# The middle of a decoder layer as one list of single results, its first nine in the self-attention's last steps

## The chip, the cores and the metric

One Trainium2 chip, one of its cores. The metric is the time on the device of one execution of the kernel, in microseconds (us), the median of three runs. Engines: TensorE (PE, matmuls), VectorE (DVE), ScalarE (ACT), GpSimd (POOL) and SyncE (SP), whose queue issues nearly all DMAs here.

## The reference, cut to what matters

A decoder layer on x [4, 512, 512] and a context y [4, 512, 256], all in 32-bit floats: a differential self-attention, a cross-attention whose last 16 context rows have weights and norms of their own, and a gated feed-forward part (1408 wide), each with a residual and a layer norm behind it.

```python
x = layernorm(x + self_attention(x) @ Wo.T)           # per head: attn1 - lam * attn2, an rms norm, gamma
q = ln((x @ Wq + bq).reshape(b, s1, 16, 32), qn_w, qn_b)            # norm over the 32 values of a head
k = ln(y[:, :-16] @ Wk + bk, kn_w, kn_b);  v = y[:, :-16] @ Wv + bv
k_dca = ln(y[:, -16:] @ Wkv_dca[:, :512] + bkv_dca[:512], kn_dca_w, kn_dca_b)
v_dca = y[:, -16:] @ Wkv_dca[:, 512:] + bkv_dca[512:]
ctx = softmax(q k.T * scale) v + softmax(q k_dca.T * scale) v_dca
x = layernorm(x + ctx @ Wo2 + bo)
x = layernorm(x + down(silu(gate(x)) * up(x)))
```

## The kernel before, in words

Every matmul of full precision is made as three matmuls of hi and lo parts (`products_of_parts`, L91). The kernel runs through self-attention (32 heads of 4 steps, steps 0 to 127 and a tail of 6, to about 662 us), the **middle** (about 654 to 887 us), the cross-attention (to about 1165 us) and the feed-forward part. `layer()` (from L1103) holds the self-attention and the middle, `back()` (L124 on) the rest, as one generator for each engine, so that its first steps can be run between those of the middle.

The middle makes, for each of the four batches, what the cross-attention reads. Its results each fill one bank of PSUM: "k" (4 tiles of keys, 12 matmuls each, 6 of them 496 wide and 6 of 16), "v" (5, values, 6 matmuls), "kvar" and "qvar" (4 each: one matmul of the squares with `head_mean`, for the variance of each head), "wo" (4, the self-attention's output product, 12 matmuls), "turn" (4, the transposes of the normalised rows x1), and "q" (4, 12 matmuls). For a batch the chain is: "wo"; on DVE the residual sum z and its moments (L2221 to L2226); on ACT the inverse deviation (L1961, L1964); on DVE x1 in four operations (L2237); on PE "turn" (L1734); hi part on ACT and lo part on DVE (L2243); "q"; centring on ACT, its square; "qvar"; on ACT a logarithm and an exponential (L1921, L1923) for the inverse root; on DVE the product with it (L2113); on ACT the affine part (L1930 to L1935); then the upper part by a cast on DVE (L2120), the lower on POOL (L2014), and SP stores both to memory. Keys go the same way from "k" on.

The order is written out by hand: `MID` is a list of groups (kind, batch), and every engine's program runs through it. Within "kvar" and "qvar" the norm of one tile follows that of the one before directly, on all engines. The first three keys' tiles are issued in step 130 of the self-attention (L1780 on). DVE splits the context's and the attention's lo parts (L2085, L2198).

`AHEAD` says how many scores ("S") of the cross-attention PE issues behind which result: one each behind three "wo" tiles of the last batch, three each behind the eight tiles of q 2 and q 3. A score (L520) reads a stack of queries and keys that SP copies back from memory with `gather(hb)` (L311), six DMAs for a head; DVE marks the keys and reads the score (L929). SP takes `gather(0)` and `gather(1)` behind the values of the last batch, `load_v(0)` and `gather(2)` behind its turnings, the rest behind qvar 2. The first transposed score (L543) starts the cross-attention proper.

Of the kernel before, what the change touches and what calls it, by code (L numbers as in the profile page):

```python
# [29 lines left out]
ALU = mybir.AluOpType  # L30
# [88 lines left out]
def back(nc, t, scratch, ps_s, ps_t, ps_o, ident, ones, m_hi, m_lo, masks, sem, middle):  # L119
# [191 lines left out]
    def sync(sp):  # L311
        def gather(h):
            batch, hb = divmod(h, NHB)
            if h >= SLOTS:

                sp.wait_ge(*slot_ready.at(slot_at["T", TT * (h - SLOTS) + TT - 1, 1] + 1))
            else:

                middle["made"](sp, (("v", B - 1, TT), ("v", B - 1, TT), ("wo", B - 1, TT - 1), ("q", B - 1, EC - 1))[h])
                middle["heads_stored"](sp, batch, hb)  # L320
# [15 lines left out]
        def load_v(batch):  # L336
            if batch >= 2:
                product(sp, "d", NHB * (batch - 1) - 1)
            else:
                middle["made"](sp, ("q", B - 2 + batch, EC - 1))  # L340
# [349 lines left out]
    def scalar(act):  # L690
        def exponentials(st, pair):
            i = slot_at["T", st, pair]
            act.wait_ge(*slot_ready.at(i + 1))
            if st >= PB and pair == 0:
# [6 lines left out]
                else:  # L701
                    act.wait_ge(*added.at(4 * h + (2 if c < 2 else 4)))
            act.activation(probs[:, st % PB, 2 * pair:2 * pair + 2, :], ps_t[i % 2][:, :, :], ACT.Exp, scale=SCALE  # L703
# [71 lines left out]
        for key in plan:  # L775
# [4 lines left out]
            elif key[0] == "step":  # L780
                h, c = divmod(key[1], TT)
                if c == 0 and 0 <= h - 3 < FC:
# [46 lines left out]
    def gpsimd(pool):  # L829
# [37 lines left out]
        for key in plan:  # L867
# [5 lines left out]
            elif key[0] == "step":  # L873
                for k in SPLIT_AT.get(key[1] - TT * (NH - 3), ()):
                    lower_wo(k)
                for batch in range(B - 1):
                    for k in SPLIT_AT.get(key[1] - TT * (NH - 2 + batch), ()):
                        lower_o(batch, k)
                if STEPS - TT <= key[1] < STEPS:
# [31 lines left out]
    def vector(dve):  # L911
# [108 lines left out]
        def mark_keys(slot):  # L1020
            if slot == 0:
                dve.wait_ge(*rows_in.at(DMA))
            middle["made"](dve, (("v", B - 1, TT), ("v", B - 1, TT), ("wo", B - 1, TT - 1), ("q", B - 1, EC - 1))[slot])
# [3 lines left out]
        MARKED = {4: 0, 7: 1, 19: 2, NLEAD - 1: 3}  # L1027
        for n, key in enumerate(plan):
# [13 lines left out]
            elif key[0] == "step":  # L1042
                h, c = divmod(key[1], TT)
                if c == 3 and 0 <= h - 5 < len(UP):
# [52 lines left out]
def layer(nc, t, scratch):  # L1097
# [54 lines left out]
    bv = place(nc, "m_bv", [2, E], 132 * KB)  # L1152
# [12 lines left out]
    DEPTH, SQ, RING = 7, 6, 3  # L1165
    y_hi = place(nc, "m_y_hi", [2, EC, S], 0, F32R)
    y_lo = place(nc, "m_y_lo", [2, EC, S], 16 * KB, F32R)
    a_raw = place(nc, "m_a_raw", [2, EC, S], 32 * KB)
    head_parts = place(nc, "m_parts", [RING, 2, S], 48 * KB)
    v_raw = place(nc, "m_v", [2, E], 60 * KB)  # L1170
    c_hi = place(nc, "m_c_hi", [2, CC, S], 140 * KB, F32R)
    c_lo = place(nc, "m_c_lo", [2, CC, S], 148 * KB, F32R)
    c_raw = place(nc, "m_c_raw", [CC, S], 156 * KB)
    squared_heads = place(nc, "m_squares", [SQ, S], 160 * KB)
    x_rows = place(nc, "m_x_in", [2, TT, E], 172 * KB)
# [1149 lines left out]
```

## Time and profile before

| | |
|---|---|
| median of three runs | 1469.73 us (1468.92 to 1470.92) |
| the profiled execution | 1471.3 us, its span 1469.5 us |
| PE busy | 1332.6 us (91% of the span), mean granted clock 0.968 |
| PE weight loads busy | 776.2 us (53%) |
| DVE busy | 990.5 us (67%) |
| ACT busy | 783.4 us (53%) |
| POOL busy | 713.5 us (49%) |
| the chain that ended last | PE 36%, issue 29%, DVE 13%, POOL 11%, ACT 7%, DMA 3% |

A share of the span is an average over stages with different limits; "issue" is time in which the engine waited for nothing that the profile shows. What is lost in a stage is read from its own windows and waits.

### The profile page before, as it was taken

Reading aid. Unit: us, or ns where it says so; the run is one execution under the profiler, and the core shown is the slowest. Engines: PE = TensorE matmul, PEld = TensorE weight load, DVE = VectorE, ACT = ScalarE, POOL = GpSimd, SP = SyncE. Lnnn points to the kernel's source line nnn. Section 1 sums busy time; section 2 is a strip of 40 time slices with the busy share of each in tenths; the row PEclk is TensorE's granted clock in tenths of the full one; section 3 lists DMA queues with packets and bytes.
Section 4 is the critical chain, followed back from the end, with each engine's and each line's share of the span. In section 5 each row is a group of like instructions: output and inputs, shape, how many; then the busy total and the mean of one; then the engine's idle time right before and its main releaser. Section 6 shows DMA issues by size and latency. Waiting matters only on the chain.

```text
span 1469.5 us, 20034 instructions
## 1 busy us (share of the span) xinstructions
PE 1332.6 (91%) x6891; PEld 776.2 (53%) x6891; DVE 990.5 (67%) x1582; ACT 783.4 (53%) x1035; POOL 713.5 (49%) x365
## 2 busy tenths in 40 slices
PE   8999988888888888889989778999998999999996
PEld 6777433333333333337767554444443478888885
DVE  7666677877778777745675768888887285444343
ACT  4221466667666666665676365677765523232331
POOL 4333366676776766651121115655666966601011
PEclk9999799999999999999999898999999999999998
DMA  7463212323222221132563646778774337010100
GB/s 275 173 244 130 79 51 66 84 81 87 68 75 79 59 70 55 59 135 103 193 226 147 186 138 183 191 221 248 213 224 143 125 132 292 1 58 0 58 29 29
DMA packets 95277, 184.08 MB, mean 125 GB/s; under 512 B 15300, under 2 KB 17732, under 8 KB 94664
## 3 DMA queue, kind: packets, MB, share of 16 engines
q1 hardware_dynamic: 95176, 182.77, 39.4%
q8 instruction: 59, 0.97, 0.3%
q14 instruction: 42, 0.34, 0.1%
HBM read 113.24 MB, written 68.42 MB: 124 GB/s over the span
## 4 chain that ended last, share of the span: by engine, by line
PE 36%; issue 29%; DVE 13%; POOL 11%; ACT 7%; DMA 3%; SPq 0%; POOLq 0%; ACTq 0%; DVEq 0%
PE self_ps_o L1688 7%; PE self_ps_s L1640 6%; DVE self_neg_max L2098 6%; PE self_ps_t L91 5%; POOL cross_partial L841 4%; PE self_ps_s L91 4%; PE self_ps_t L1663 3%; PE self_ps_t L1673 2%; ACT self_probs L1856 2%; PE self_ps_t L1677 2%; PE self_ps_o L549 1%; PE self_ps_o L91 1%; POOL cross_out L848 1%; PE self_ps_t L1766 1%; POOL f_down_lo L899 1%
## 5 line engine op out<-in xcount | busy, mean ns | idle before, releaser
L2098 DVE TENSOR_REDUCE self_neg_max<-self_ps_s 128x1 f32<-128x512 f32 x512 | 322.9, 683 | 114.4 <-PE self_ps_s L1640 114.3
L1856 ACT ACTIVATE self_probs<-self_ps_t 128x1024 f32<-128x1024 f32 x256 | 248.5, 1022 | 110.0 <-PE self_ps_t L1663 107.2
L2000 POOL TENSOR_TENSOR self_partial<-self_probs 128x1024 f32<-128x1024 f32 x64 | 156.8, 2469 | 158.2 <-ACT self_probs L1856 158.2
L1640 PE MATMUL self_ps_s<-self_k_stack,self_q_stack 48*128 48x512 f32 x512 | 175.8, 445 | 37.1 <-DVE self_neg_max L2098 30.2
L929 DVE TENSOR_REDUCE cross_minima<-self_ps_s 128x32 f32<-128x512 f32 x256 | 162.5, 681 | 22.1 <-PE self_ps_s L520 16.6
L1688 PE MATMUL self_ps_o<-self_probs,self_v 128*32 128x512 f32 x1024 | 140.7, 622 | 24.3 <-DVE self_first L2128 12.6
L2000 POOL TENSOR_TENSOR self_partial<-self_partial,self_probs 128x1024 f32<-128x1024 f32 x64 | 157.4, 2480 | 3.3 <-ACT self_probs L1856 2.2
L703 ACT ACTIVATE cross_probs<-self_ps_t 128x1024 f32<-128x1024 f32 x128 | 125.6, 1021 | 50.9 <-PE self_ps_t L543 48.9
L1640 PEld LDWEIGHTS self_ps_s<-self_k_stack,self_q_stack 48*128 48x128 f32 x512 | 77.4, 193 | 123.4 <-DVE self_neg_max L2098 112.7
L91 PE MATMUL self_ps_t<-f_y_hi,f_up_hi 128*128 128x512 f32 x352 | 137.4, 390 | 0.5 <-DVE f_y_lo L995 0.5
L91 PE MATMUL self_ps_t<-f_y_lo,f_up_hi 128*128 128x512 f32 x352 | 137.0, 389 | 0.0
L2014 POOL TENSOR_TENSOR m_parts<-m_centred,m_parts 128x512 fp32r<-128x512 f32 x32 | 42.1, 1317 | 192.2 <-DVE m_parts L2120 192.2
L1663 PE MATMUL self_ps_t<-self_q_stack,self_k_stack 50*128 50x512 f32 x512 | 129.6, 456 | 0.4 <-ACT self_probs L1856 0.3
L841 POOL TENSOR_TENSOR cross_partial<-cross_probs 128x1024 f32<-128x1024 f32 x32 | 75.7, 2385 | 96.7 <-ACT cross_probs L703 96.7
L1663 PEld LDWEIGHTS self_ps_t<-self_q_stack,self_k_stack 50*128 50x128 f32 x512 | 59.2, 193 | 90.5 <-issue 55.8
L520 PE MATMUL self_ps_s<-cross_k_stack,cross_q_stack 96*128 96x512 f32 x256 | 94.6, 435 | 11.4 <-DVE cross_minima L929 11.4
L909 POOL TENSOR_TENSOR f_x<-f_scaled,f_x 128x512 f32<-128x512 f32 x16 | 20.2, 1288 | 174.6 <-DVE f_scaled L1003 174.4
L1081 DVE SCALAR_TENSOR_TENSOR f_hidden<-self_ps_t,f_s_up,f_silu 128x512 f32<-128x512 f32 x44 | 33.0, 750 | 95.1 <-PE self_ps_t L91 94.7
L543 PE MATMUL self_ps_t<-cross_q_stack,cross_k_stack 100*128 100x512 f32 x256 | 81.9, 422 | 0.2 <-ACT cross_probs L703 0.2
L841 POOL TENSOR_TENSOR cross_partial<-cross_partial,cross_probs 128x1024 f32<-128x1024 f32 x32 | 76.6, 2394 | 0.0
L91 PEld LDWEIGHTS self_ps_t<-f_y_hi,f_up_hi 128*128 128x128 f32 x352 | 66.1, 188 | 15.3 <-DVE f_y_lo L995 1.2
L91 PEld LDWEIGHTS self_ps_t<-f_y_lo,f_up_hi 128*128 128x128 f32 x352 | 66.1, 188 | 13.6
(287 smaller groups left out, 2665.3 us busy)
## 6 DMA issues: line engine op xcount, KB each, us to landing
self_q_stack<-scratch_q SPq DMA_DIRECT2D x192, 64.0 KB, 2.2
self_k_stack<-scratch_k SPq DMA_DIRECT2D x192, 64.0 KB, 2.2
cross_q_stack<-scratch_cq SPq DMA_DIRECT2D x48, 256.0 KB, 5.0
cross_k_stack<-scratch_ck SPq DMA_DIRECT2D x48, 256.0 KB, 6.9
scratch_q<-parts SPq DMA_DIRECT2D x8, 1024.0 KB, 4.0
scratch_k<-parts SPq DMA_DIRECT2D x8, 1024.0 KB, 4.0
scratch_ck<-m_parts SPq DMA_DIRECT2D x16, 512.0 KB, 2.8
scratch_cq<-m_parts SPq DMA_DIRECT2D x16, 512.0 KB, 2.8
```

What stands on the lines that cost most here:

```text
L91: mm = pe.matmul(out, stationary[i], moving[j], start=first and n == 0, stop=last and n == len(terms) - 1)
L520: pe.matmul(tile[:, :], q_stack[0:STACK, h % SLOTS, u, n * P:(n + 1) * P], k_stack[0:STACK, h % SLOTS, u, :], start=True, stop=True).then_ ...
L543: mm = pe.matmul(ps_t[i % 2][:, j, :], k_stack[0:ROWS, h % SLOTS, 2 * pair + j, c * P:(c + 1) * P], q_stack[0:ROWS, h % SLOTS, 2 * pair + ...
L703: act.activation(probs[:, st % PB, 2 * pair:2 * pair + 2, :], ps_t[i % 2][:, :, :], ACT.Exp, scale=SCALE).then_inc(slot_read.sem, 1)
L841: pool.tensor_tensor(total, former if c == 1 else total, probs[:, st % PB, 2 * pair:2 * pair + 2, :], ALU.add).then_inc(added.sem, 1)
L929: dve.tensor_reduce(minima[:, col, :], tile[:, :].rearrange("p (g k) -> p g k", k=DCA), AX_X, ALU.max, negate=True).then_inc(scores_read.s ...
L1640: pe.matmul(bank[:, :], q_stack[rows, h % SLOTS, pair, n * P:(n + 1) * P], k_stack[rows, h % SLOTS, pair, :], start=True, stop=True).then_ ...
L1663: mm = pe.matmul(slot[:, g, :], k_stack[rows, h % SLOTS, pair, c * P:(c + 1) * P], q_stack[rows, h % SLOTS, pair, :], start=True, stop=True)
L1688: mm = pe.matmul(ps_o[HW * u:HW * (u + 1), :], v[:, batch, c, head * HW:(head + 1) * HW], probs[:, (TT * h + c) % PB, u, :], start=c == 0, ...
L1856: act.activation(probs[:, st % PB, 2 * pair:2 * pair + 2, :], slot[:, :, :], ACT.Exp, scale=SCALE).then_inc(turn_read, 1)
L2000: pool.tensor_tensor(total, former if c == 1 else total, probs[:, st % PB, heads, :], ALU.add).then_inc(added, 1)
L2098: dve.tensor_reduce(neg_max[:, h % 2, col:col + 1], bank[:, :], AX_X, ALU.max, negate=True).then_inc(scores_read, 1)
```

## The change

The middle becomes one list of single results, and each engine runs through that list. The norm of a head's tile has an entry of its own (`knorm`, `qnorm`: affine part, upper part, lower part, store), which stands behind later products and turnings. The first nine results, v 0 to 4 and k 0 to 3 of batch 0, are made one in each of the steps 122 to 130. The context of batches 0 and 1 is loaded at head 22 and split at steps 104 to 110, by ACT and POOL; the masked bias rows of the values are made once at step 112, so that a masked value is one DVE operation. Keys are centred on DVE, from PSUM; the product with the inverse root goes to POOL, as do the lo parts of context and attention. There are eight buffers each of centred tiles and squares, four of values and of parts. The last batch's query norms (`LAST`) are done in steps 0 to 4 of the cross-attention. The scores ahead and the steps of SP's generator (`NEXT`) stand at other results.

```diff
-        MID = (("c", 0), ("k", 0), ("c", 1), ("a", 0), ("v", 0), ("wo", 0), ("kvar", 0), ("x1", 0), ("k", 1), ("a", 1),
-               ("turn", 0), ("kvar", 1), ("c", 2), ("q", 0), ("wo", 1), ("v", 1), ("qvar", 0), ("x1", 1), ("c", 3),
-               ("k", 2), ("a", 2), ("turn", 1), ("kvar", 2), ("wo", 2), ("q", 1), ("v", 2), ("qvar", 1), ("x1", 2),
-               ("k", 3), ("v", 3), ("a", 3), ("turn", 2), ("kvar", 3), ("wo", 3), ("x1", 3), ("q", 2), ("turn", 3),
-               ("qvar", 2), ("q", 3), ("qvar", 3))
+        MID = (
+            some("v", 0) + some("k", 0) + some("k", 1) + some("a", 0) + some("kvar", 0) + some("v", 1, 0, 2) +
+            some("wo", 0) + some("knorm", 0) + some("kvar", 1) + some("x1", 0) + some("v", 1, 2, 3) + some("turn", 0) +
+            some("a", 1) + some("v", 1, 3) + some("knorm", 1) + some("q", 0) + some("c", 2) +
+            some("wo", 1) + some("k", 2, 0, 2) + some("x1", 1) + some("k", 2, 2) + some("qvar", 0) + some("turn", 1) +
+            some("qnorm", 0) + some("a", 2) + some("kvar", 2) + some("q", 1) +
+            some("wo", 2) + some("knorm", 2) + some("v", 2, 0, 2) + some("x1", 2) + some("v", 2, 2, 3) + some("qvar", 1) +
+            some("turn", 2) + some("qnorm", 1) + some("a", 3) + some("v", 2, 3) + some("q", 2) + some("c", 3) +
+            some("wo", 3) + some("k", 3, 0, 2) + some("x1", 3) + some("k", 3, 2) + some("qvar", 2) + some("turn", 3) +
+            some("qnorm", 2) + some("kvar", 3) + some("q", 3) + some("knorm", 3) + some("v", 3, 0, 2) + some("qvar", 3) +
+            some("v", 3, 2))
+        LAST = some("qnorm", B - 1)
...
+        PRE, PRE_FROM = 2 * EC + 1, STEPS - 6
+        early = {PRE_FROM + n: key for n, key in enumerate(mid_keys[:PRE])}
+        split_in = {TT * 26 + 2 * n: ("c", n // CC, n % CC) for n in range(2 * CC)}
...
-        AHEAD = {("wo", B - 1, n): 1 for n in range(1, TT)}
-        AHEAD |= {(m, batch, j): 3 for m, batch in (("q", B - 2), ("q", B - 1)) for j in range(EC)}
+        for m, start, end, count in (("turn", 0, 4, 1), ("kvar", 0, 4, 1), ("q", 0, 4, 3), ("v", 0, 2, 1), ("qvar", 0, 4, 1),
+                                     ("v", 2, 5, 1)):
+            AHEAD |= {key: count for key in some(m, B - 1, start, end)}
...
+        def last_norms(act, st):
+            if st < EC:
+                apply_affine(act, ("q", B - 1, st), affine_last)
+        def last_uppers(dve, st):
+            if 1 <= st <= EC:
+                upper_head(dve, ("q", B - 1, st - 1))
+        def last_lowers(pool, st):
+            if 1 <= st <= EC:
+                lower_head(pool, ("q", B - 1, st - 1))
...
         gather(0)
+        yield
         gather(1)
-        yield
         load_v(0)
-        gather(2)
         yield
         bias(0)
         yield
+        gather(2)
+        bias(1)
         gather(3)
+        middle["store_last"](sp)
         load_v(1)
-        bias(1)
...
-                    if h == 26:
+                    if h == 22:
                         load_bv()
                         load_c(0)
+                        load_c(1)
...
+                NEXT = [("x1", 1, 0), ("k", B - 1, EC - 1), ("qnorm", B - 2, EC - 1), ("v", B - 1, 1)]
-                    if (m, batch) in (("turn", 1), ("v", B - 1), ("turn", B - 1), ("qvar", B - 2)):
+                    if key in NEXT:
                         next(ahead)
...
+                    if st in early:
+                        middle(*early[st])
                     for key in pvs[st]:
...
-                        for key in mid_keys[:NS]:
-                            middle(*key)
...
+                    elif m in ("kvar", "qvar"):
+                        i = heads_at[m[0], batch, j]
+                        pool.wait_ge(scale_done, i + 1)
+                        pool.tensor_tensor(head_tile(i), head_tile(i), squares_tile(i), ALU.mult).then_inc(scaled_done, 1)
...
+                def centre_keys(batch, j):
+                    dve.tensor_scalar(tile[:, 0:MAIN], bank[:, 0:MAIN], bias3[:, 1, j:j + 1], None, ALU.add)
+                    dve.tensor_scalar(tile[:, MAIN:S], bank[:, MAIN:S], bias3[:, 2, j:j + 1], None, ALU.add
+                                      ).then_inc(keys_centred, 1)
...
+                    if st == TT * 28:
+                        dve.tensor_scalar(bv[:, 1, :], bv[:, 0, :], masks[:, 0:1], None, ALU.mult)
+                        dve.tensor_scalar(bv[:, 2, :], bv[:, 2, :], masks[:, 1:2], None, ALU.mult).then_inc(bv_set, 1)
```

## Rows read from the trace of the kernel before

**Rows 1.** Waits of PE, 640 to 890 us: total us, times, longest.
```profile
PE self_ps_s L520 <- DVE cross_minima L929: 8.2, 3, 7.3
PE self_ps_t L91 <- ACT m_squares L1921: 8.2, 1, 8.2
...
PE self_ps_t L1734 <- DVE m_x_in L2237: 2.6, 1, 2.6
```

**Rows 2.** Windows: us, busy (count) of PE, PEld, DVE, ACT, POOL; clock, DMA, GB/s.
```profile
632.90:662.32 29.42, 24.36 (x165) 10.42 (x161) 10.33 (x8) 17.70 (x23) 16.87 (x7) 1.00 0.53 181
662.32:833.40 171.08, 152.88 (x663) 118.51 (x664) 105.41 (x172) 102.67 (x193) 31.97 (x24) 0.95 0.51 175
...
819.10:824.90 5.80, 5.80 (x14) 4.54 (x15) 1.45 (x2) 2.67 (x5) 2.46 (x2) 0.50 1.07 230
...
833.40:886.76 53.36, 40.40 (x158) 29.36 (x157) 39.60 (x65) 28.50 (x46) 10.08 (x8) 0.90 0.43 138
...
886.20:896.60 10.40, 9.38 (x20) 6.22 (x21) 8.84 (x16) 3.98 (x4) 1.75 (x2) 0.50 1.02 265
```

**Rows 3.** Timeline of PE: start and length in us, line, out<-in, shapes.
```profile
654.38 0.49 PE L91 MATMUL self_ps_s<-m_c_hi,w_hi 128*128 128x496 f32 x1
...
656.41 0.47 PE L91 MATMUL self_ps_s<-m_c_hi,w_hi 128*128 128x496 f32 x1
...
681.12 0.39 PE L91 MATMUL self_ps_t<-w_hi,m_y_hi 128*128 128x512 f32 x1
...
683.84 0.39 PE L91 MATMUL self_ps_t<-w_hi,m_y_hi 128*128 128x512 f32 x1
...
847.48 0.86 PE L520 MATMUL self_ps_s<-cross_k_stack,cross_q_stack 96*128 96x512 f32 x3
848.18 0.60 PE L1734 MATMUL self_ps_t<-self_ident,m_x_in 128*128 128x128 f32 x4
...
849.93 1.88 PE L1743 MATMUL self_ps_t<-m_squares,self_head_mean 128*128 128x512 f32 x4
851.65 1.02 PE L1743 MATMUL self_ps_o<-m_squares,self_head_mean 128*128 128x512 f32 x2
```

**Rows 4.** Timeline of PE, ACT, DVE and POOL, batch 0 from "wo" to turning.
```profile
686.56 1.88 PE L1743 MATMUL self_ps_t<-m_squares,self_head_mean 128*128 128x512 f32 x4
...
687.62 0.69 ACT L1921 ACTIVATE m_squares<-self_ps_t,m_eps 128x512 f32<-128x512 f32 x1 [15.03 <-PE self_ps_t L1743]
...
688.87 0.67 ACT L1921 ACTIVATE m_squares<-self_ps_t,m_eps 128x512 f32<-128x512 f32 x1
...
688.21 0.18 DVE L2226 BATCH_NORM_AGGREGATE m_moments<-m_stats 128x2 f32<-128x6 f32 x1
...
696.99 0.84 DVE L2120 CAST m_parts<-m_centred 128x512 fp32r<-128x512 f32 x1 [0.82 <-ACT m_centred L1932]
697.75 2.85 DVE L2237 TENSOR_SCALAR m_x_in<-m_a_raw,m_moments,m_rstd 128x512 f32<-128x512 f32 x4
...
697.91 1.50 POOL L2014 TENSOR_TENSOR m_parts<-m_centred,m_parts 128x512 fp32r<-128x512 f32 x1 [0.36 <-DVE m_parts L2120]
```

**Rows 5.** The same timeline beside POOL, one tile's durations (min/median/max, ns), and costliest groups.
```profile
634.82 5.59 POOL L2000 TENSOR_TENSOR self_partial<-self_partial,self_probs 128x1024 f32<-128x1024 f32 x2
...
635.32 5.63 DVE L2085 TENSOR_TENSOR m_c_lo<-m_c_raw,m_c_hi 128x512 fp32r<-128x512 f32 x2
...
835.82 1.92 DVE L2237 TENSOR_SCALAR m_x_in<-m_a_raw,m_moments,m_rstd 128x512 f32<-128x512 f32 x4
...
L2120 DVE CAST m_parts<-m_centred x32: 412/422/1109, 691.2 to 884.4; 128x512 fp32r<-128x512 f32 x32
...
L2014 POOL TENSOR_TENSOR m_parts<-m_centred,m_parts 128x512 fp32r<-128x512 f32 x32 | 42.1, 1317 | 192.2 <-DVE m_parts L2120 192.2
```

**Rows 6.** SP's queue, then DMA issues: KB each, median us to landing.
```profile
901.03 1.27 SPq L323 DMA_DIRECT2D cross_q_stack<-scratch_cq  x3
...
cross_k_stack<-scratch_ck SPq DMA_DIRECT2D x3, 256.0 KB, 6.0
```

More of the change, by code:

```diff
@@ L781, in scalar @@
                 h, c = divmod(key[1], TT)
+                middle["last_norms"](act, key[1])
                 if c == 0 and 0 <= h - 3 < FC:
@@ L878, in gpsimd @@
                         lower_o(batch, k)
+                middle["last_lowers"](pool, key[1])
                 if STEPS - TT <= key[1] < STEPS:
@@ L1043, in vector @@
                 h, c = divmod(key[1], TT)
+                middle["last_uppers"](dve, key[1])
                 if c == 3 and 0 <= h - 5 < len(UP):
@@ L1284, in piece_of @@
             return t[m][rows, :]
-        MID = (("c", 0), ("k", 0), ("c", 1), ("a", 0), ("v", 0), ("wo", 0), ("kvar", 0), ("x1", 0), ("k", 1), ("a", 1),
[3 rows of a table removed]
-               ("qvar", 2), ("q", 3), ("qvar", 3))
-        COUNT = {"k": EC, "v": TT + 1, "kvar": EC, "wo": TT, "turn": EC, "q": EC, "qvar": EC}
-        mid_keys = [(m, batch, j) for m, batch in MID for j in range(COUNT.get(m, 0))]
+        USED_UP = ("wo", "xwk", "xwq", "xwv")
+        place_of = {key: EC * USED_UP.index(key[0][:3]) + n for m in USED_UP
+                    for n, key in enumerate(p for p in PIECES3 if p[0][:3] == m)}
@@ new lines, in layer, with some @@
+        COUNT = {"c": CC, "a": EC, "k": EC, "v": TT + 1, "kvar": EC, "knorm": EC, "wo": TT, "x1": 1, "turn": EC, "q": EC,
+                 "qvar": EC, "qnorm": EC}
+        def some(m, batch, start=0, end=None):
+            return [(m, batch, j) for j in range(COUNT[m])][start:end]
+        MID = (
[9 more added lines that the diff above has]
+            some("v", 3, 2))
@@ new lines, in upper_head, with lower_head @@
+        def upper_head(dve, key):
+            i = heads_at[key]
+            dve.wait_ge(normed_done, i + 1)
+            former = max((n for n in range(i) if PARTS_AT[n] == PARTS_AT[i]), default=None)
+            if former is not None:
+                parts_stored(dve, former)
+            dve.tensor_copy(head_parts[PARTS_AT[i]][:, 0, :].bitcast(F32R), head_tile(i)).then_inc(head_hi, 1)
+        def lower_head(pool, key):
+            i = heads_at[key]
+            pool.wait_ge(head_hi, i + 1)
+            parts = head_parts[PARTS_AT[i]]
+            pool.tensor_tensor(parts[:, 1, :].bitcast(F32R), head_tile(i), parts[:, 0, :], ALU.subtract).then_inc(head_lo, 1)
@@ L1966, in _ @@
                     elif m == "turn":
[L1967 to L1970 removed]
+                        mid_ready(act, key)
+                        act.activation(y_hi[slot][:, j, :], mid_tile(key), ACT.Copy).then_inc(y_hi_done, 1)
                 cross_scalar(act)
@@ new lines, in _ @@
+                    if key in early.values():
+                        continue
+                    if m == "v":
+                        add_bias(batch, j)
+                    elif m == "k":
+                        centre_keys(batch, j)
+                    elif m == "wo":
+                        if j == 0:
+                            dve.wait_ge(x_rows_in[slot], DMA * (batch // 2 + 1))
+                        i = TT * batch + j
+                        mid_ready(dve, key)
+                        z = x_rows[slot][:, j, :]
+                        dve.tensor_tensor(z, mid_tile(key), z, ALU.add).then_inc(z_done, 1)
+                        dve.wait_ge(z_done, i + 1)
+                        dve.bn_stats(stats[:, slot, j, :], z).then_inc(stats_done, 1)
+                        dve.wait_ge(stats_done, i + 1)
+                        dve.bn_aggr(moments[:, slot, j, :], stats[:, slot, j, :]).then_inc(moments_done, 1)
```

493 lines of the change are left out of this document (244 added, 249 removed).

## The prediction

> **What bounds the kernel now.** I read the page first: TensorE (PE) is busy for 91% of the span, yet "issue" and the other engines hold much of the chain that ended last, so the question is where PE stands still. Then the waits of PE between the last steps of the self-attention and the start of the cross-attention [rows 1]; the reader is to see two large ones, 8.2 us ahead of a result of the middle and 7.3 us just ahead of the cross-attention, and that a wait for one turning is only 2.6. Then the windows of the three stretches in which the edits lie [rows 2]: A, the tail of the self-attention (29.42 us, PE busy 24.36); B, the middle up to the end of the last "wo" product (171.08, busy 152.88); C, from there to the first transposed score of the cross-attention (53.36, busy 40.40). Then the prices of PE's results, as distances of starts in the timeline [rows 3]: 2.03 us for a key result (656.41 − 654.38), 2.72 for a "wo" or query result of twelve matmuls (683.84 − 681.12), half of it, 1.36, for a value result of six; 0.23 for one score (0.70 for three, to 848.18), 0.44 for a turned tile (1.75 for four), 0.86 for a variance (1.72 for two). Last the way from "wo" to the turning in the batch whose turning did wait [rows 4].
>
> By these prices B holds 12 or 13 key, 20 value, 16 "wo", 12 turned, 8 query and 24 variance results: about 144 us, so 27 of its 171 are lost (waits, and matmuls at the lower clock). C holds about 38 of work and loses 15.3.
>
> **The change, part by part.** The profiled run took 1471.3 us (span 1469.5 and 1.8 around it), 1.6 above the median of 1469.73; I make the sum on the profiled run and take 1.6 off at the end.
>
> *A, nine results early.* Five values and four keys go into the last nine steps, where before three keys stood. The six more take 5 × 1.36 + 2.03 = 8.8 us. The stretch has 29.42 − 24.36 = 5.06 us in which PE does nothing [rows 2]. If they fill it, A ends 3.7 us later with 8.8 us of later work done: a gain of 5.1. If they find no gap, it is 0. I take 5.1, as the operands (split 12 steps earlier) wait for nothing there. What they lay on the Vector engine (DVE) is nine reads of PSUM, in steps where it did 10.33 of 29.42 us: nothing. The context's lo parts leave DVE, where two stood at 2.8 each beside two adds of GpSimd (POOL) [rows 5]; the two masked bias rows put about as much back at another step: nothing, at most 1.2.
>
> *B, keys' centring to DVE, scaling and lo parts to POOL, norms behind the products.* ACT loses the centring of the keys, POOL gains 32 products of two SBUF operands at 1.3 (the price of its lo parts [rows 5]). Work on PE: 8 keys, 10 values, 12 variances, 16 "wo", 12 turned, 12 queries, 8 query variances, 129 us. What decides is whether each turning is covered. Before, the last moments of batch 0 are there at 688.39, x1 ends at 700.60, 14.0 after the last "wo" product gave way to a variance at 686.56 [rows 4]; PE had results for 11.4 of these and waited 2.6.
> After, between "wo" and x1 DVE has the four upper parts of the normalised keys, each followed by a lower part on POOL. For two engines at once there are these rows: an upper part of 0.41 alone took up to 1.11, and 0.84 where a POOL operation ran beside it; the four operations of x1 took 1.92 alone and 2.85 with one POOL operation in their time [rows 4, 5]; the context's two lo parts took 2.8 each, the length of the two POOL adds beside them [rows 5]. So a POOL operation beside costs a DVE operation between nothing and its own length of 1.3. After the change four lower parts and four scalings stand on POOL back to back just then, a state that only the lo-part rows show, so I take nearly the whole length.
> Turning 0, counted from the last product: moments at 1.8; four uppers alternating with lowers, to about 7; ACT does the four variances of batch 1 first, at 1.25 each (688.87 − 687.62 [rows 4]), and has the inverse deviation at 6.4, before the uppers end; then x1 alternates with the scalings, 4 × (0.48 + 1.1), to 13.2. PE's cover is 3.44 (variances) and 1.36 (a value): it waits 8.4. Turning 2: the same with two value sums ahead of x1, done at 14.5, cover 3 × 1.36 + 3.44 = 7.5: it waits 7.0. Turnings 1 and 3 have keys and variances of 11.6 between: covered. A wait of such a length is followed by slow matmuls: after the one of 8.2 the granted clock was 0.50 for 5.8 us, after the one of 7.3 for 10.4 [rows 1, 2]; half is lost, 2.9 and, a little less, 2.5. With 1.5 of small waits B loses 8.4 + 7.0 + 5.4 + 1.5 = 22.3 instead of 27: a gain of 4.6. The ends: 0.9 instead of 1.1 or 1.3 of each POOL operation makes it 8; none, 21 (the rival below).
>
> The Trainium skill, "SBUF — State Buffer", section "Who interferes with whom", says that VectorE and GpSimd share a port pair as an exclusive lock for a whole instruction, taken by VectorE's copies, casts and tensor_scalar in a fast mode and by operations with two SBUF inputs, and not by those that read PSUM. By it the uppers and x1 alternate with POOL in full, which gives the time above or 1 to 2 us more; the row of x1 beside one POOL operation gave 0.93.
>
> *C, the last batch.* Work: 4 keys, qvar 2, 4 turned, kvar 3, 4 queries, 5 values, qvar 3 and 29 scores, 44.7 us. The first score now stands behind turned tile 0 of the last batch. It needs the stack copies of head 0, gather(0), which SP issues behind the store of x1 of the last batch. That store waits for x1, which ends some 12 us after "wo". Three copies take 1.27 us to issue, six 2.5, and the key stack's land 6.0 after their issue [rows 6]: 8.3 with a little overlap. PE has tile 0 and the rest of qvar 2 to do meanwhile, so it waits 7.0 us. All that is behind PE's queue waits too: the other tiles, the queries, and the lo parts that DVE reads from them. A further 3.3 where DVE's read of a score stands behind uppers of queries 2, 0.4 for gather(1), 3.6 behind the uppers of keys 3; and the lower clock after the wait, 5.7 (the 10.4 of [rows 2] halved, and a short one). Loss 20.4 instead of 15.3: 5.1 worse. Below: no more loss than before (0). Above: copies that share the queues with the middle's loads, +6 (another landing).
>
> *D, the start of the cross-attention.* gather(2) is issued only after the store of the last value result, the last of the list (before: at the turning of the last batch, tens of us earlier). The first score of head 2 comes 2 to 3 us after the first transposed score; value sum, store and 8.3 for the copies put it at about 10: 6.8 us of wait. The uppers of the last queries, moved into the cross-attention's steps 0 to 4, lie on DVE and POOL ahead of the reads there: +2 (bounds 0 and 4 × (0.41 + 1.3) = 6.8). Before, these first 10.4 us ran at half clock [rows 2], with DVE busy for 8.84 of them: up to 1.6 could come back, and the new wait brings a slow stretch of its own; I set these against each other. Worse by 8.8. If a score waits out of the critical chain, it is 2.
>
> *Sum:* 1471.3 − 5.1 − 4.6 + 5.1 + 8.8 = 1475.5; less 1.6: 1473.9, rounded **1474**.
>
> **The rivals.**
> *POOL hardly hinders DVE (faster).* Then the uppers end 4 × 0.41 behind the moments, and x1 takes 1.92 to 2.85 from the time of the inverse deviation. For it: the row with one POOL operation [rows 4]; against it: the two lo parts [rows 5]. It decides from the point at which x1 of batch 2 ends within its cover of 7.5 us after "wo". Turning 0 waits 4.2 less, turning 2 7.0 less, the clock costs 2.5 less, the score behind the uppers 2.5 less: 1474 − 16.2 = 1458.
> *The stack copies land later (slower still).* Three gathers are now waited for, each beside loads and stores of the middle, in windows with a DMA share of 0.51 and 0.43 [rows 2]. Half a landing more for each, 3 × 3 = 9: 1483. Against it: the row of 6.0 is from a time with such traffic.
> *The early results find no room.* The tail's idle PE lies in waits of under 1 us for ACT's exponentials, and a value of 1.36 put in one pushes the next step. Then A gains nothing: 1479.
>
> **How the numbers follow.** A measurement of this kernel can tell about 0.2% (2.9 us) from no change, so "same" is 1466.8 to 1472.7. The forecast case has 0.45, its own range 1466 to 1481; of it 0.01 lies below, 0.14 in "same", 0.30 above. POOL hardly hindering: 0.28, its range 1452 to 1467, 0.27 faster and 0.01 same. Late copies 0.14, all slower. No room 0.13, 0.12 slower and 0.01 same. Together faster 0.28, same 0.16, slower 0.56. Cases of both signs hold most of the chance, so the range reaches over both: the first rival's middle less 2 (its slower half stays in) and 4 above the late copies: 1456 to 1487.
>
> **What would show it.** In the profile after: A right if the last head mean of the self-attention starts about 4 us later and nine results lie ahead of it. B right if PE waits for x1 ahead of turnings 0 and 2 by about 8 and 7 us and not ahead of 1 and 3, with uppers of over 1 us beside POOL; wrong if these waits are under 3. C right if the first score waits about 7 us for a DMA of the stacks, and the first transposed score starts at about 882; D right if a score of head 2 waits again, some 3 us on, and no later head does. The prediction is wrong most easily in the two waits for copies: if SP reaches them earlier than I walk it, 10 us of the loss go and the change is faster.

## The result, and the profile after

The changed kernel takes 1482.93 us (median of 4 runs, 1478.96 to 1484.06), the one before 1470.08 in the same sitting: a ratio of 1.0087, interval 1.0066 to 1.0108. It is slower by 12.9 us; the forecast was 1474, its range 1456 to 1487. Measured again with three of the experiments, the ratio was 1.0072 (1.0047 to 1.0097); where an experiment is compared with the changed kernel from another set, I use the middle of the two, 1.008. In the experiments' sets a kernel's times spread over 6 to 20 us, so only ratios to the kernel before, run in turns, are compared; by the intervals such a difference has an uncertainty of 3 to 5 us. The profile of e3_gather0 fell in a slow execution with a lower clock, and only its waits are read.

The profiled execution (1482.0 us, span 1479.8) in windows of the same stretches as [rows 2]: A, the tail from the same matmuls on, B to the last "wo" product, in it the matmuls behind the waits for turnings 0 and 2, and C to the first transposed score. Columns as there.

```profile
631.68:667.91 36.23, 33.80 (x206) 17.48 (x202) 11.69 (x19) 17.81 (x23) 16.57 (x7) 1.00 0.34 116
667.91:812.55 144.64, 132.63 (x580) 104.85 (x581) 78.56 (x117) 83.55 (x147) 79.09 (x60) 0.96 0.47 166
705.40:712.00 6.60, 6.54 (x29) 6.00 (x30) 4.03 (x6) 4.65 (x9) 2.70 (x3) 0.69 0.55 201
784.60:791.00 6.40, 6.38 (x29) 5.90 (x30) 4.32 (x7) 4.54 (x8) 1.90 (x2) 0.73 0.56 207
812.55:879.85 67.30, 52.38 (x199) 37.26 (x197) 40.80 (x69) 32.62 (x55) 26.55 (x20) 0.87 0.53 161
```

With the work that was moved between them (8.8 us more in A, 15.5 less in B, 6.7 more in C, all by [rows 3]), the stretches compare with the prediction so:

| stretch | forecast | measured | how | again (e0_after) |
|---|---|---|---|---|
| ahead of A | 0 | −1.2 | 631.68 − 632.90 | +3.2 |
| A, tail | −5.1 | −2.0 | 36.23 − 29.42 − 8.8 | −2.0 |
| B, to the last "wo" | −4.6 | −10.9 | 144.64 − 171.08 + 15.5 | −1.5 |
| C, to the first transposed score | +5.1 | +7.2 | 67.30 − 53.36 − 6.7 | +7.3 |
| D, from there to the end | +8.8 | +17.2 | (1479.8 − 879.85) − (1469.5 − 886.76) | +13.4 |
| sum | +4.2 | +10.3 | 1479.8 − 1469.5 | +20.4 |

The last column is the second profile of the changed kernel, taken with the experiments. A and C come out alike in both; B differs by 9.5 us, all of it a stretch at half clock (the last section), and D by 3.8. There is only one profile of the kernel before, so how much of B's gain lasts stays open. In the first profile the middle reaches the first transposed score 6.9 us earlier than before, and D takes it all back and 10 us more. The waits of PE, 640 to 910 us (total, times, longest), beside [rows 1]:

```profile
PE self_ps_s L520 <- DMA cross_k_stack<-scratch_ck: 16.6, 3, 8.5
PE self_ps_t L1849 <- DVE m_x_rows L2331: 12.0, 2, 7.3
PE self_ps_s L520 <- DVE cross_minima L933: 7.0, 4, 3.0
```

The wait for a DMA of the stacks, absent in [rows 1], is now the largest, and x1 (`m_x_rows`) follows. The two long waits of [rows 1] are gone. One more lies behind this window, at 924.85, for the bias rows that SP copies into the query stack. Here is the start of the cross-attention, SP's queue and then PE (start, length, line; in brackets the wait and what ended it):

```profile
880.04 1.33 SPq L322 DMA_DIRECT2D cross_q_stack<-scratch_cq  x3
...
897.01 10.88 SPq L1454 DMA_DIRECT2D scratch_cq<-m_parts  x4
908.13 0.75 SPq L341 DMA_DIRECT2D cross_v<-scratch_cv  x1
...
912.07 1.27 SPq L322 DMA_DIRECT2D cross_q_stack<-scratch_cq  x3
...
914.80 0.51 SPq L330 DMA_DIRECT2D cross_q_stack<-self_m_hi  x1
...
879.85 0.70 PE L543 MATMUL self_ps_t<-cross_q_stack,cross_k_stack 100*128 100x512 f32 x2 [0.35 <-DVE m_v L2207]
...
888.93 1.19 PE L520 MATMUL self_ps_s<-cross_k_stack,cross_q_stack 96*128 96x512 f32 x2 [7.13 <-DMA cross_k_stack<-scratch_ck]
...
924.85 0.80 PE L543 MATMUL self_ps_t<-cross_q_stack,cross_k_stack 100*128 100x512 f32 x1 [4.57 <-DMA cross_q_stack<-self_m_lo]
```

gather(2) begins at 880.04, behind the last value's store, and head 2's first score waits 7.13. Then SP stands for 11 us in the four stores of the last queries, whose lower parts POOL makes between its sums, to 907.89; the value loads, the wait for all stores (to 912.07) and gather(4) follow, and the bias rows of head 2 go out only at 914.80. The first transposed score of head 2 waits 4.57 for them.

### The profile page after: what moved, and what is told of

Same layout as the page of the kernel before. It is cut to its first block, busy times and chain, and to the rows that moved or that the text cites. A ratio compares the mean times of both kernels' runs of the same rounds, so it can differ in the third digit from the quotient of the medians.

```text
span 1479.8 us, 20007 instructions
## 1 busy us (share of the span) xinstructions
PE 1334.7 (90%) x6891; PEld 777.8 (53%) x6891; DVE 973.4 (66%) x1553; ACT 771.7 (52%) x1003; POOL 787.0 (53%) x421
## 4 chain that ended last, share of the span: by engine, by line
PE 39%; issue 30%; DVE 12%; POOL 11%; ACT 3%; DMA 3%; SPq 1%; POOLq 0%; ACTq 0%; DVEq 0%
PE self_ps_o L1804 8%; PE self_ps_t L91 7%; PE self_ps_s L1756 6%; DVE self_neg_max L2220 6%; PE self_ps_s L91 4%; POOL cross_partial L844 4%; PE self_ps_t L1779 3%; PE self_ps_t L1789 2%; ACT self_probs L1971 2%; PE self_ps_t L1793 2%; PE self_ps_o L91 2%; DMA cross_k_stack<-scratch_ck 1%; POOL cross_out L851 1%; PE self_ps_t L1881 1%; POOL f_down_lo L903 1%
## 5 line engine op out<-in xcount | busy, mean ns | idle before, releaser
L520 PE MATMUL self_ps_s<-cross_k_stack,cross_q_stack 96*128 96x512 f32 x256 | 101.2, 455 | 26.7 <-DMA cross_k_stack<-scratch_ck 16.6
L913 POOL TENSOR_TENSOR f_x<-f_scaled,f_x 128x512 f32<-128x512 f32 x16 | 20.2, 1288 | 175.0 <-DVE f_scaled L1007 174.8
L520 PEld LDWEIGHTS self_ps_s<-cross_k_stack,cross_q_stack 96*128 96x128 f32 x256 | 48.9, 200 | 65.8 <-DVE cross_minima L933 40.7
L2066 POOL TENSOR_TENSOR rotated<-rope_products 128x512 f32<-128x512 f32 x16 | 26.2, 1640 | 90.6 <-DVE rope_products L2148 90.4
```

The source lines that it names most:

```text
L520: pe.matmul(tile[:, :], q_stack[0:STACK, h % SLOTS, u, n * P:(n + 1) * P], k_stack[0:STACK, h % SLOTS, u, :], start=True, stop=True).then_ ...
```

## The experiments

The first set undoes or moves one thing each.

**e1_gather2 and e5_gather2b: the copies of head 2 earlier.** In SP's generator, e1 behind gather(1), e5 one step later, behind the stores of batch 3's keys:

```diff
         gather(1)
         load_v(0)
+        gather(2)          # e1
         yield
+        gather(2)          # e5, a step of its own: ("knorm", 3, 3) in NEXT
+        yield
         bias(0)
         yield
-        gather(2)
         bias(1)
```

> Only the place of gather(2) in SP's queue is moved: from behind the store of the last value to directly behind gather(1) and load_v(0), where it waits for the last query product and nothing else. Theory (head 2's first scores wait for copies that SP issues too late, 7.13 us in the trace of the changed kernel): that wait goes, the scores at half clock behind it go with it, and the time falls by 6 to 9 us from 1482.9, to 1474 to 1477. Rival (the start of the cross-attention is held by the bias rows of head 2 and by the last queries' uppers anyway): the wait goes and the 4.57 us wait for a bias row grows by as much, less than 2 us gained, 1481 or more.

Measured: 1.0076 (1.0059 to 1.0093), nothing gained. The 7.13 us wait is gone, and another is there. First DVE in the changed kernel, then SP, DVE and PE of e1:

```profile
868.18 0.43 DVE L1474 CAST m_parts<-m_centred 128x512 fp32r<-128x512 f32 x1 [2.27 <-DMA scratch_ck<-m_parts]
```

```profile
864.77 1.27 SPq L322 DMA_DIRECT2D cross_q_stack<-scratch_cq  x3
866.09 1.38 SPq L322 DMA_DIRECT2D cross_k_stack<-scratch_ck  x3
868.97 8.95 SPq L1454 DMA_DIRECT2D scratch_ck<-m_parts  x4
...
875.76 0.43 DVE L1474 CAST m_parts<-m_centred 128x512 fp32r<-128x512 f32 x1 [6.20 <-DMA scratch_ck<-m_parts]
...
877.44 0.80 PE L520 MATMUL self_ps_s<-cross_k_stack,cross_q_stack 96*128 96x512 f32 x1 [6.94 <-DVE cross_minima L933]
```

The key and query tiles of the last batch share three buffers of parts. The fourth upper part of batch 3's keys needs the first one's store, which now lands behind six copies of 256 KB: DVE waits 6.20 for it (2.27 in the changed kernel), and the score whose bank DVE has yet to read waits 6.94 instead of 3.00. Neither the theory nor the rival had this.

> gather(2) alone is moved again, this time to directly behind the stores of batch 3's keys. Theory (late copies cost the start of the cross-attention; the first place failed because the copies held back the stores that the fourth upper part waits for): no wait for a DMA at head 2's first score, the wait of the score behind the keys' uppers stays at 3 us and does not grow to 6.9, first transposed score within 1 us of the changed kernel's place, 5 to 8 us faster than the changed kernel: ratio to it 0.995 to 0.997. Rival (head 2's scores are held by DVE or by the bias rows whatever the copies do): the wait for the bias rows grows by what the other loses, less than 2 us gained.

Measured: 1.0060 (1.0034 to 1.0085) where the changed kernel in the same set had 1.0072: 1.8 us, inside the noise. From the first transposed score of head 0 to that of head 1 it took 17.9 us instead of 21.8, so the copies did cost 4 there. But the bias rows of head 0 now stand behind gather(2), and the first transposed score waits for them:

```profile
892.56 0.74 PE L544 MATMUL self_ps_t<-cross_q_stack,cross_k_stack 100*128 100x512 f32 x2 [3.31 <-DMA cross_q_stack<-self_m_lo]
```

**e2_bias2: the bias rows of head 2 ahead of the value loads.**

```diff
         middle["store_last"](sp)
+        bias(2)
+        middle["heads_stored"](sp, 1, 0)
+        gather(SLOTS)
         load_v(1)
         middle["all_stored"](sp)
         for h in range(NH):
-            if h + SLOTS < NH:
+            if 0 < h and h + SLOTS < NH:
                 gather(h + SLOTS)
...
-            if h + 2 < NH:
+            if 0 < h and h + 2 < NH:
                 bias(h + 2)
```

> Only SP's order behind the last queries' stores is changed: the bias rows of head 2 and gather(4) come ahead of load_v(1) and of the wait for all stores. Theory (the wait of 4.57 us ahead of head 2's first transposed score is SP's: it stands at stores, value loads and gather(4) when the bias rows are ready): the rows are issued about 4 us earlier, the wait falls below 1 us, the slow stretch behind it goes: 4 to 7 us faster than 1482.9, 1476 to 1479. Rival (the rows are issued as soon as the maxima of head 2 are there, because head 2's scores are late): the wait stays, 1482 to 1484.

Measured: 1.0037 (1.0022 to 1.0053), 6 us faster (3 to 10 by the intervals). SP of e2, then PE at the first transposed score of head 2, which has no wait in brackets any more:

```profile
903.66 10.88 SPq L1457 DMA_DIRECT2D scratch_cq<-m_parts  x4
917.39 0.51 SPq L330 DMA_DIRECT2D cross_q_stack<-self_m_hi  x1
...
926.84 0.74 PE L546 MATMUL self_ps_t<-cross_q_stack,cross_k_stack 100*128 100x512 f32 x2
```

From the first transposed score of head 1 to that of head 2 it took 16.9 us; in the changed kernel 23.2, in the kernel before 16.2. The theory stands for the wait: counted from the first transposed score, SP issues the rows at 30.8 us, the changed kernel at 35.0, and the four stores are ahead of them in both. What held them were the value loads, the wait for all stores and gather(4).

That is not all of the 6 us by which head 1 is shorter. In e7 and e8, below, the rows go out in the same order and are not waited for at head 2, and head 1 still takes 20.2 to 21.6 us. There one upper part of the last queries, a cast of 0.41 by itself, takes 2.3 to 4.6 us on DVE; in e2 that cast took 0.79.

**e3_gather0: the copies of head 0 behind the last "wo" product.**

```diff
-NEXT = [("x1", 1, 0), ("k", B - 1, EC - 1), ("qnorm", B - 2, EC - 1), ("v", B - 1, 1)]
+NEXT = [("x1", 1, 0), ("wo", B - 1, TT - 1), ("qnorm", B - 2, EC - 1), ("v", B - 1, 1)]
```

> Only gather(0) is moved in SP's queue: from behind the store of x1 of the last batch to behind the last wo product. Theory (the first score waits 8.55 us only because its copies are issued late): it finds its copies landed, the wait and the slow matmuls behind it go, 9 to 12 us faster than 1482.9: 1471 to 1474. Rival (the middle's last part is held by the chain from the turning over the queries to DVE's reads): the wait comes back at the scores behind turned tiles, queries or gather(1), under 4 us gained, 1479 or more.

Measured: 1.0029 (1.0009 to 1.0049), 7.5 us faster (4 to 11 by the intervals), short of the 9 expected. In the changed kernel the copies begin at 821.15, right behind the store of x1, and the score at 833.15 waits 8.55:

```profile
820.66 0.37 SPq L1586 DMA_DIRECT2D scratch_x<-m_x_rows  x1
821.15 2.68 SPq L322 DMA_DIRECT2D cross_q_stack<-scratch_cq  x3
824.19 1.29 SPq L322 DMA_DIRECT2D cross_k_stack<-scratch_ck  x3
...
833.15 0.77 PE L520 MATMUL self_ps_s<-cross_k_stack,cross_q_stack 96*128 96x512 f32 x1 [8.55 <-DMA cross_k_stack<-scratch_ck]
```

In e3 that score waits 2.60 us, and for ACT, whose logarithm of batch 2's query variances has yet to free a bank:

```profile
847.51 0.50 PE L520 MATMUL self_ps_s<-cross_k_stack,cross_q_stack 96*128 96x512 f32 x1 [2.60 <-ACT m_squares L2038]
```

**e4_norms: the key norms of batches 0 and 2 behind x1.**

```diff
-some("wo", 0) + some("knorm", 0) + some("kvar", 1) + some("x1", 0) + some("v", 1, 2, 3)
+some("wo", 0) + some("kvar", 1) + some("x1", 0) + some("knorm", 0) + some("v", 1, 2, 3)
...
-some("wo", 2) + some("knorm", 2) + some("v", 2, 0, 2) + some("x1", 2)
+some("wo", 2) + some("v", 2, 0, 2) + some("x1", 2) + some("knorm", 2)
```

> Only the order of the list is changed: the key norms of batches 0 and 2 stand behind x1 instead of ahead of it. Theory (POOL's lower parts beside x1 and the uppers ahead of it make the turnings late): the four operations of x1 take 2 to 4 us instead of 5.5, turning 0 waits about 4 us instead of 7.3 (ACT's four variances of batch 1 stay ahead of the inverse deviation), turning 2 at most 2 instead of 4.7: 4 to 7 us faster, 1476 to 1479. Rival (the wait is ACT's, whose inverse deviation is behind the variances): both waits keep their length within 1 us, 1482 to 1484.

Measured: 1.0018 (0.9990 to 1.0047), 9 us faster (4 to 14 by the intervals), more than the 4 to 7 expected and by its middle the most of any single move. The changed kernel, DVE, POOL and PE around turning 0:

```profile
694.90 3.58 DVE L1474 CAST m_parts<-m_centred 128x512 fp32r<-128x512 f32 x4
699.80 5.51 DVE L2331 TENSOR_SCALAR m_x_rows<-m_x_rows,m_moments,m_rstd 128x512 f32<-128x512 f32 x4 [1.32 <-ACT m_rstd L2048]
...
695.37 5.45 POOL L1480 TENSOR_TENSOR m_parts<-m_centred,m_parts 128x512 fp32r<-128x512 f32 x4 [7.02 <-DVE m_parts L1474]
700.78 5.65 POOL L2113 TENSOR_TENSOR m_centred<-m_centred,m_squares 128x512 f32<-128x512 f32 x4
...
705.46 1.09 PE L1849 MATMUL self_ps_t<-self_ident,m_x_rows 128*128 128x128 f32 x4 [7.34 <-DVE m_x_rows L2331]
```

and e4:

```profile
699.12 2.46 DVE L2331 TENSOR_SCALAR m_x_rows<-m_x_rows,m_moments,m_rstd 128x512 f32<-128x512 f32 x4 [4.82 <-ACT m_rstd L2048]
...
694.95 4.98 POOL L2113 TENSOR_TENSOR m_centred<-m_centred,m_squares 128x512 f32<-128x512 f32 x4 [7.29 <-ACT m_squares L2040]
702.00 5.64 POOL L1480 TENSOR_TENSOR m_parts<-m_centred,m_parts 128x512 fp32r<-128x512 f32 x4 [2.07 <-DVE m_parts L1474]
...
701.73 1.09 PE L1849 MATMUL self_ps_t<-self_ident,m_x_rows 128*128 128x128 f32 x4 [4.29 <-DVE m_x_rows L2331]
```

The reader is to see that x1 begins at the inverse deviation in both, 6.7 us behind the last "wo" product (at 693.14 and 692.47), so the uppers ahead of it held nothing here. What it loses is the company of POOL's operations, a lower part and four scalings: 5.51 becomes 2.46. Batch 2's four took 5.73 in the changed kernel and 1.91 here, and turning 2 no longer waits. ACT's four variances ahead of the inverse deviation remain: the 4.29. In e7 they stand behind turning 0, and that wait goes too.

The second set.

**e0_after: the changed kernel again.**

> The changed kernel itself once more, on the chip of the three runs beside it, as their measure. Every theory expects a ratio to the kernel before inside 1.0066 to 1.0108, and the waits of its first trace: 8.5 for gather(0), 7.1 for gather(2), 7.3 and 4.7 ahead of turnings 0 and 2, 4.6 for the bias rows of head 2.

The ratio is the 1.0072 above, the waits are as expected but for the one at head 2's bias rows (0.7 instead of 4.57), and yet its middle took 9.5 us longer (from the last head mean to the first transposed score 222.8 instead of 213.3). What that is stands in the last section. Head 1 took 22.3 us without the wait for the rows: here an upper part of the last queries held DVE over the length of two adds of POOL, and a score waited 2.94 for it.

```profile
914.24 4.57 DVE L1474 CAST m_parts<-m_centred 128x512 fp32r<-128x512 f32 x1
...
913.84 4.68 POOL L844 TENSOR_TENSOR cross_partial<-cross_partial,cross_probs 128x1024 f32<-128x1024 f32 x2
```

**e6_pre3: three results early instead of nine.**

```diff
-        PRE, PRE_FROM = 2 * EC + 1, STEPS - 6
+        PRE, PRE_FROM = NS, STEPS - 6
```

> Only three results (three values) are made early, in steps 122 to 124, instead of nine; two values and four keys of batch 0 stand behind the tail. Theory (results early fill PE's gaps in the tail, 3.3 us of 8.9 for six): the tail ends about 7 us earlier and 10.9 us of work come behind it, 3 to 4 us slower than the changed kernel, ratio to it 1.002 to 1.003. Rival (no room in the tail): no difference, within 1 us. Third (the early results lengthen the steps by more than they save): 2 us or more faster.

Measured: 1.0098 (1.0067 to 1.0129), 3.8 us slower than the changed kernel beside it, as the theory has it, but the intervals of the two overlap. In the traces the tail from a fixed transposed score to its last head mean took 36.5 us here, 42.5 with nine: six results of 10.8 us by [rows 3] cost 6.0. Some matmuls of e6's tail ran at half clock, which made it some 0.8 us longer, so the six gain about 4 us there; the times alone do not tell that from nothing.

**e7_all: the moves together**, and batch 1's variances behind turning 0:

```diff
-some("wo", 0) + some("knorm", 0) + some("kvar", 1) + some("x1", 0) + some("v", 1, 2, 3) + some("turn", 0) +
-some("a", 1) + some("v", 1, 3) + some("knorm", 1)
+some("wo", 0) + some("x1", 0) + some("v", 1, 2) + some("turn", 0) + some("kvar", 1) + some("knorm", 0) +
+some("a", 1) + some("knorm", 1)
...
```

> The moves together: gather(0) behind the last wo product, gather(2) behind batch 3's key stores, the bias rows of head 2 and gather(4) ahead of load_v(1), key norms behind x1; also the variances of batch 1 behind turning 0, with all three values of batch 1 ahead of it as cover. Theory (the waits add): none of the waits for gather(0), gather(2), bias rows, turnings above 2 us; the sum of the single gains, 8 + 6 + 7 + 10 with some 5 lost where they meet and 3 gained for turning 0: 20 to 30 us faster than the changed kernel, 1453 to 1463 where the kernel before takes 1470, so faster than both. Rival (the middle is held by DVE or by the clock, a gain in one place is given back in the next): less than 12 us, no faster than the kernel before by 0.2%.

Measured: 0.9925 (0.9903 to 0.9948): 21.6 us faster than the changed kernel beside it, and 11 faster than the kernel before. A second measurement, e7_again, gave 0.9948 (0.9922 to 0.9975). So the list is a gain once its waits are taken out, 8 to 11 us. Its waits, 640 to 960 us:

```profile
PE self_ps_s L524 <- DVE cross_minima L937: 11.4, 11, 3.0
PE self_ps_t L547 <- DMA cross_q_stack<-self_m_lo: 3.4, 1, 3.4
PE self_ps_s L524 <- ACT m_squares L2042: 2.6, 1, 2.6
```

Turnings and stacks are waited for by 0.3 us at most. One wait of 3.4 is left over the 2 us expected, for the bias rows of head 0.

The third set tries that, and two parts of the change.

**e7_again: all moves once more.**

> The kernel of all moves (e7_all) once more, as the measure of the two that follow on the same chip. Every theory expects 0.990 to 0.995 of the kernel before, and 3.4 us of wait for the bias rows of head 0 ahead of the first transposed score.

The ratio is the 0.9948 above, and the wait is 3.2.

**e8_bias0: the bias rows of head 0 ahead of gather(2).**

```diff
         load_v(0)
         yield
-        gather(2)
-        yield
         bias(0)
+        gather(2)
         yield
         bias(1)
...
-NEXT = [("x1", 1, 0), ("wo", B - 1, TT - 1), ("qnorm", B - 2, EC - 1), ("knorm", B - 1, EC - 1), ("v", B - 1, 1)]
+NEXT = [("x1", 1, 0), ("wo", B - 1, TT - 1), ("qnorm", B - 2, EC - 1), ("knorm", B - 1, EC - 1)]
```

> As e7_all, but SP issues the bias rows of head 0 ahead of gather(2) instead of behind it and two value stores. Theory (the first transposed score waits 3.39 us because four small copies stand behind six large ones): the wait goes, 2 to 4 us faster than e7_all, and gather(2) still lands in time. Rival (the score waits for the value sum of the last batch or for DVE's reads just as long): within 1 us of e7_all.

Measured: 0.9956 (0.9928 to 0.9983), no gain over e7_again's 0.9948: what the rival said. The wait for the rows is gone, and the same score now waits for the last value sum, which waits for the store that frees its buffer:

```profile
PE self_ps_t L546 <- DVE m_v L2210: 4.3, 1, 4.3
...
874.92 0.75 DVE L2210 SCALAR_TENSOR_TENSOR m_v<-self_ps_t,m_masks,m_bv 128x512 f32<-128x512 f32 x1 [4.18 <-DMA scratch_cv<-m_v]
```

In e7 that sum had waited 2.85. gather(2) stands ahead of the value stores in both; here the bias rows do too, and the first of these stores goes out 5.7 us behind the last key store instead of 3.4.

**e9_last: the last queries' norms in the middle's list again** (on top of e8).

```diff
-            some("v", 3, 2))
-        LAST = some("qnorm", B - 1)
+            some("v", 3, 2) + some("qnorm", B - 1))
+        LAST = []
...
```

> As e8_bias0, but the norms of the last batch's queries stand at the end of the middle's list again, before the cross-attention's steps 0 to 4, as in the kernel before. Theory (in the steps their uppers stand among DVE's reads and their lowers among POOL's sums, and the ring of parts ties them to stores): the first 32 transposed scores take 2 to 4 us less, but what stands ahead of the first exponentials on ACT and DVE makes the first head later: between 2 us faster and 2 us slower than e8_bias0. Rival (the steps hide them wholly, and the middle does not): 4 us or more slower.

Measured: 0.9977 (0.9944 to 1.0009), against 0.9956 for e8: 3 us slower, not beyond the intervals, and between the ranges of theory and rival. In the traces head 0 takes 5.3 us longer and head 1 5.0 less (16.7 instead of 21.6, with no upper part of these queries in it). The first transposed score comes 8.9 us later after the last head mean, but this profile has the half clock of the last section at the start of its middle, which is worth about as much, so nothing is read from that. That moving these norms into the steps cost time on the whole is not shown: what head 1 loses by it, head 0 gains.

**e10_dve: the scalings back on DVE** (on the changed kernel).

```diff
-                        pool.wait_ge(scale_done, i + 1)
-                        pool.tensor_tensor(head_tile(i), head_tile(i), squares_tile(i), ALU.mult).then_inc(scaled_done, 1)
+                        dve.wait_ge(scale_done, i + 1)
+                        dve.tensor_tensor(head_tile(i), head_tile(i), squares_tile(i), ALU.mult).then_inc(scaled_done, 1)
```

> The changed kernel with one part undone: the product with the inverse root is on DVE again, not on POOL. Theory (x1 is long because POOL operations stand beside each of its four): the four scalings of batch 1 no longer do, x1 of batch 0 takes 2 to 3.5 us instead of 5.5, turning 0 waits 4 to 5 us instead of 7.3; 32 more operations of 0.7 to 1.1 lie on DVE where most is hidden: 2 to 6 us faster than the changed kernel, ratio to the kernel before 1.003 to 1.006. Rival (POOL's part in it is small, DVE's own queue makes the turning late): the wait stays within 1 us or grows, ratio 1.007 or more.

Measured: 1.0048 (1.0019 to 1.0078), some 4.7 us faster, not beyond the intervals; in the range of the theory but not as it said. DVE and PE of e10 at turning 0:

```profile
700.29 4.62 DVE L2337 TENSOR_TENSOR m_centred<-m_centred,m_squares 128x512 f32<-128x512 f32 x4
704.84 1.90 DVE L2327 TENSOR_SCALAR m_x_rows<-m_x_rows,m_moments,m_rstd 128x512 f32<-128x512 f32 x4
...
706.89 1.09 PE L1849 MATMUL self_ps_t<-self_ident,m_x_rows 128*128 128x128 f32 x4 [6.88 <-DVE m_x_rows L2327]
```

x1 takes 1.90 us with nothing of POOL beside it. But the four scalings stand ahead of it on DVE, and beside POOL's lower parts they take 4.62: turning 0 waits 6.9, little less than 7.3. Turning 2, with its scalings behind x1, waits 1.8 instead of 4.7.

## Why the prediction was right, and where it was short

The sign came as forecast, and so did the places of four large waits: turnings 0 and 2, gather(0) and gather(2). A fifth, for the bias rows of head 2, was not in it. That the time lies in the range says less, as the range reached from 14 us faster to 17 slower. The terms:

- **A** was put too high: a gain of 5.1, all of the 5.06 idle, where 2.0 came. The step that failed is "if they fill it": 36.23 − 33.80 = 2.43 us stayed idle, in the waits for ACT ahead of the two head means and of the first result behind them. The other 0.6 is price: a result put between two steps cost more than in [rows 3], a value 1.57 us from 632.34 to 633.91 instead of 1.36, a key 2.10 from 652.16 to 654.26 instead of 2.03. Against three values early (e6) the six results gain about 4 in the trace.
- **B** had the right mechanism, and e4 shows it: turning 0 waited 7.3 (8.4 forecast), turning 2 4.7 (7.0), turnings 1 and 3 not at all for x1. The uppers took 3.58 instead of some 5.2 and ended 1.3 ahead of the inverse deviation, which came at 6.6 (6.4 forecast), so at turning 0 ACT and not the uppers set the start of x1. x1 took 5.51 instead of 6.3: an operation of x1 beside POOL lost 0.9 us, a quarter of 5.51 − 1.92, and not 1.1 to 1.3, so the row of x1 with one POOL operation [rows 4] was the better price. The slow stretches that I put behind both waits at 5.4 us took less: granted clocks of 0.69 and 0.73 over some 6.5 us each, 2.0 and 1.7 lost. Loss about 16 in this profile, forecast 22.3; the half clock of e0_after's was in no term. The rival of an unhindered DVE falls with e4 and e10. The Trainium skill, "SBUF — State Buffer", section "Who interferes with whom", has the engine that issues first hold the shared ports for its whole instruction, with the other blocked. The traces agree on which operations suffer: the loss was 0.9 of the 1.4 that a POOL operation took at x1, and nearly the whole of two adds (4.57 for a cast of 0.41) in e0_after's head 1.
- **C** was right in its place (8.55 forecast as 7.0; 2.1 and 3.0 at the uppers forecast as 3.3 and 3.6). Its terms add up to 20.0 and not to the 20.4 written. Two errors offset each other, which is luck: x1 of the last batch was done 8 us after "wo", not 12, as no norm stood ahead of it, and the copies took 12.0 us from the first issue to the score, not 8.3. That is the rival of late copies, in one of the three gathers it named. The wait at the keys' uppers was in part not DVE's work but a store's landing, 2.27 of it; e1 shows that it grows to 6.20.
- **D** was the large miss: 8.8 forecast, 17.2 and 13.4 measured. gather(2) came as forecast (7.13 for 6.8). The step that failed is the sentence on the last queries' norms, +2. It priced their uppers beside POOL operations of 1.3; in those steps they stood beside adds of 2.4, and the four took 4.4 us, in e0_after 6.8, instead of 1.6 alone. And it left out SP: their stores, and the value loads, the wait for all stores and gather(4) behind them, now stand ahead of the bias rows of head 2, which came late. e2 gives 6 us back by putting the rows ahead of the last three. With these 6 the forecast would have been about 1480. How the two causes share the 6 to 7 us that head 1 lost is not settled: whichever ends last shows as the wait.

In sum the forecast was 4.2 us and the first profile shows 10.3: A and C short by 5, B too dark by 6, D short by 8, and 1.2 gained ahead of A. That errors of both signs met is luck too. The places that I named hold 8.5 + 7.1 + 12.0 us of waits. e3 and e4 gained 7.5 and 9 from theirs, and e2 6 from the place that I had not named; gather(2)'s alone gave nothing back in two attempts, because in SP's queue whatever stood behind it became late in turn: the key stores in e1, the bias rows of head 0 in e5 and e7, the value stores in e8.

What stays open: how much of C and D is the queue's order and how much the time that the copies need beside one another. No run has fewer or smaller copies. Open too is what the uppers in the cross-attention's steps cost by themselves: e9 moves the stores along with them.

## What to carry to other kernels

A step that is moved takes its stores along: walk the DMA queue's own program past the new place and ask who is behind the store. Price its DVE work by the POOL operations that stand beside it in the new place, not by those of the old one. Where others wait for a result, keep pairs of DVE and POOL operations that both work in SBUF away from the operations that make it: the norms put behind x1 instead of ahead of it were worth some 9 us here. And where a reorganisation comes out slower, take its waits out one by one before giving it up: five moves turned 13 us of loss into 8 to 11 of gain.

## What the runs showed of the hardware that was not expected

The same kernel's matmuls at the start of the middle, with no long wait ahead of them, ran at full clock in one execution and at half clock in another. First the changed kernel's profile, then that of e0_after, the 15.5 us from the first result behind the tail on:

```profile
667.90:683.40 15.50, 15.49 (x74) 12.01 (x74) 5.72 (x12) 10.83 (x19) 5.10 (x5) 1.00 0.60 207
```

```profile
672.30:687.80 15.50, 15.44 (x49) 13.44 (x50) 3.65 (x9) 4.72 (x9) 0.00 (x0) 0.50 0.52 189
```

PE is busy throughout in both; at a granted clock of 0.50 (1.2 of 2.4 GHz) it makes 49 matmuls where it makes 74 at 1.00. In e0_after the half clock lasts to about 692.7. Turning 0 then comes 47.1 us behind the first result instead of 37.6, behind the same wait of 7.34, so all of the 9.5 us by which the two middles differ arises here. e9_last's profile begins its middle in the same way:

```profile
669.20:684.70 15.50, 15.49 (x49) 13.49 (x50) 3.70 (x9) 4.71 (x8) 0.00 (x0) 0.50 0.52 189
```

Why the clock differs is not shown. It is worth as much as any of the moves tried here: a stage of one profile must not be compared with a stage of another before their clocks are.
